# The reversed tokens of x loaded as a second input instead of copied by ScalarE

**Profiler page.** How to read it: one execution, slowest core, us unless ns; L and a number is a source line. 1 busy time by engine, 2 the same in 40 slices (tenths; PEclk the granted TensorE clock), 3 DMA queues, 4 the chain that set the end, 5 groups by cost and what they waited for, 6 DMA issues and landing times.

```text
span 173.6 us, 2519 instructions
## 1 busy us (share of the span) xinstructions
PE 164.1 (95%) x790; PEld 132.7 (76%) x790; DVE 125.2 (72%) x258; ACT 99.4 (57%) x163; POOL 79.9 (46%) x88
## 2 busy tenths in 40 slices
PE   6999995999999999999999999999999999999960
PEld 2777664757888875888888888888888888899960
DVE  1349989999999997992636989672489975341651
ACT  2350799011105319656379985768999987773320
POOL 2008699989989994990200542204009620000221
PEclk9999999999999999999999999999999999999996
DMA  4999962001000000000000000010000100000021
GB/s 118 350 309 415 364 232 60 0 4 60 0 0 4 0 0 2 0 0 4 2 0 0 0 4 0 4 57 0 0 4 2 62 0 0 0 0 4 0 94 35
DMA packets 6158, 9.49 MB, mean 55 GB/s; under 512 B 832, under 2 KB 4224, under 8 KB 6144
## 3 DMA queue, kind: packets, MB, share of 16 engines
q1 hardware_dynamic: 5712, 8.86, 14.8%
q10 hardware_dynamic: 432, 0.45, 0.9%
HBM read 8.23 MB, written 1.07 MB: 54 GB/s over the span
## 4 chain that ended last, share of the span: by engine, by line
PE 74%; DMA 6%; DVE 5%; POOL 4%; issue 3%; ACT 2%; ACTq 1%; POOLq 0%; DVEq 0%
PE psum L841 44%; PE psum L801 12%; PE psum L800 6%; POOL xs_b L405 3%; DMA kd<-in_kd 3%; DMA tok<-in_x 3%; PE psum L788 3%; DVE prod_a L597 2%; PE psum L877 2%; PE psum L775 2%; PE psum L817 2%; DVE xs_a L597 1%; DVE tok L624 1%; PE psum L809 1%; PE psum L885 1%
## 5 line engine op out<-in xcount | busy, mean ns | idle before, releaser
L841 PE MATMUL psum<-hidden,wr 128*128 128x512 f32 (+1 forms) x312 | 67.6, 372 | 0.0
L841 PEld LDWEIGHTS psum<-hidden,wr 128*128 128x128 f32 x312 | 54.2, 189 | 9.6
L656 DVE TENSOR_TENSOR hidden<-ring,hidden 128x512 fp32r<-128x512 f32 x36 | 27.0, 765 | 23.3 <-ACT hidden L543 23.3
L523 ACT ACTIVATE ring<-psum,scales 128x512 f32<-128x512 f32 x44 | 29.8, 687 | 18.8 <-PE psum L841 18.4
L543 ACT ACTIVATE hidden<-ring 128x512 fp32r<-128x512 f32 x44 | 26.7, 630 | 2.7 <-DVE ring L650 2.2
L417 POOL TENSOR_TENSOR kv<-tok,k 128x512 f32<-128x512 f32 x16 | 16.7, 1068 | 18.9 <-PE psum L801 16.5
L616 DVE TENSOR_REDUCE y<-qy 128x64 f32<-128x512 f32 x32 | 20.9, 679 | 0.1
L607 DVE TENSOR_TENSOR qy<-psum,tok 128x512 f32<-128x512 f32 x32 | 20.9, 684 | 0.0
L423 POOL TENSOR_TENSOR hidden<-ring,hidden 128x512 fp32r<-128x512 f32 x8 | 11.9, 1489 | 18.7 <-ACT hidden L543 18.7
L383 POOL TENSOR_SCALAR rstd<-mv 128x4 f32<-128x4 f32 (+1 forms) x9 | 2.5, 276 | 36.6 <-DVE mv L689 29.9
L801 PE MATMUL psum<-kv,toep 128*128 128x256 f32 x64 | 19.0, 379 | 0.0
(11 more groups left out here) (92 smaller groups left out, 239.4 us busy)
## 6 DMA issues: line engine op xcount, KB each, us to landing
w<-in_w SPq DMA_DIRECT2D x4, 704.0 KB, 8.1
toep<-lags_out SPq DMA_DIRECT2D x4, 512.0 KB, 7.4
tok<-in_x SPq DMA_DIRECT2D x4, 256.0 KB, 4.0
xT<-in_xT SPq DMA_DIRECT2D x3, 256.0 KB, 5.8
out_x<-tok SPq DMA_DIRECT2D x3, 256.0 KB, 2.0
spec<-in_spec SPq DMA_DIRECT2D x1, 385.0 KB, 5.3
xT<-in_xT SPq DMA_DIRECT2D x2, 128.0 KB, 3.9
out_x<-tok SPq DMA_DIRECT2D x2, 128.0 KB, 2.5
```

Of the source, the lines that this page charges most:

```text
L523: nc.scalar.activation(ring_of(b), src, func, scale=scale).then_inc(act_ready, 1)
L656: v.tensor_tensor(t[:, 1, b[2], :], ring_of(b), t[:, 0, b[2], :].bitcast(F32), ALU.subtract)\
L841: ins = nc.tensor.matmul(out, wt, xt, start=(i == 0), stop=(i == len(todo) - 1))
```

**Old kernel.**

| | before |
|---|---|
| median of 3 runs | 175.16 us (174.69 to 176.28) |
| profiled execution: time | 175.35 us |
| profiled execution: span | 173.6 us |
| PE busy | 164.1 us (95%) |
| DVE busy | 125.2 us (72%) |
| ACT busy | 99.4 us (57%) |
| POOL busy | 79.9 us (46%) |
| moved by DMA | 9.49 MB |
| chain that ended last | PE 74%, DMA 6%, DVE 5%, POOL 4% |

**Task.**

```python
# attention, per sequence
q, k, v = Wq u + bq, Wk u + bk, Wv u + bv            # (b, 128, 256)
k  = irfft(rfft(ssm_k_kernel, 512) * rfft(k, 512))[..., :256] + ssm_k_D * k
kv = k[:, :, None] * v[:, None]                        # 8 x 8 pairs in each of 16 groups
y  = irfft(rfft(kv, 512) * rfft(ssm_kernel, 512))[..., :256] + kv * D
y  = (q * y).sum(over the k index) @ Wo.T + bo
x  = layernorm(u + y)
# feed-forward
h  = silu(x W1 s1) * (x W2 s2)
h  = gelu(h H1 t1); h = gelu(h H2 t2)                  # 512 wide
out = layernorm(x + h W3 s3)
```

**Modification.** The host hands over a second array, the tokens of each tile in reverse order, and ScalarE's queue loads it in the same five pieces: two of them between wqkv and bqkv, three behind kd. The store of lags is issued right behind them, ahead of all of ScalarE's steps. ScalarE's five copies go; the order of the other steps is the same.

```diff
 ACT_ORDER = """
-    xrev 0-3; spe 0-3; xrev 4; k2 0; wsum 0; ...
+    spe 0-3; k2 0; wsum 0; ...
 """
...
         loads += [f"xT{i}" for i in range(len(XT_PIECES))]
+        loads += [f"xTb{i}" for i in range(len(XT_PIECES))]
...
-        back_ready = sem("back_ready")
...
         @block.scalar
         def _(act):
             act.dma_start(wqkv[:], a["wqkv"]).then_inc(loaded["wqkv"], 16)
+            for i in range(2):
+                lo, hi = XT_PIECES[i]
+                act.dma_start(xTb[:, lo:hi, :], a["xTb"][:, lo:hi, :]).then_inc(loaded[f"xTb{i}"], 16)
             act.dma_start(bqkv[:], a["bqkv"].partition_broadcast(P)).then_inc(loaded["bqkv"], 16)
             act.dma_start(lags[:, P - 1:], a["lags"]).then_inc(loaded["lags"], 16)
             act.dma_start(dcol[:], a["dd"]).then_inc(loaded["lags"], 16)
             act.dma_start(kd[P - 32:, :], a["kd"]).then_inc(loaded["kd"], 16)
+            for i in range(2, len(XT_PIECES)):
+                lo, hi = XT_PIECES[i]
+                act.dma_start(xTb[:, lo:hi, :], a["xTb"][:, lo:hi, :]).then_inc(loaded[f"xTb{i}"], 16)
+            act.wait_ge(lags_ready, 1)
+            act.dma_start(lags_out.ap(), lags[:]).then_inc(lags_stored, 16)
...
-                elif s[0] == "xrev":
-
-                    lo, hi = XT_PIECES[s[1]]
-                    act.wait_ge(loaded[f"xT{s[1]}"], 16)
-                    nc.scalar.activation(xTb[:, lo:hi, :], xT[:, lo:hi, ::-1], ACT.Copy).then_inc(back_ready, 1)
-                    if s[1] == 2:
-                        act.wait_ge(lags_ready, 1)
-                        act.dma_start(lags_out.ap(), lags[:]).then_inc(lags_stored, 16)
...
                     nc.tensor.matmul(out[:, 2 * P:], xT[:, t, :], wqkv[:, 2 * P:], start=True, stop=True)
-                    pe.wait_ge(back_ready, nth["xrev", piece])
+                    pe.wait_ge(loaded[f"xTb{piece}"], 16)
                     nc.tensor.matmul(out[:, 0:2 * P], xTb[:, t, :], wqkv[:, 0:2 * P], start=True, stop=True)\
                         .then_inc(made["qkv"], 1)
...
     arrays = {
         "xT": split.transpose(4, 2, 0, 1, 3).reshape(D, TILES, P),
+        "xTb": split.transpose(4, 2, 0, 1, 3).reshape(D, TILES, P)[:, :, ::-1],
```

More of the change, by code:

```diff
@@ L86 @@
 ACT_ORDER = """
[L87 to L96, removed]
+    spe 0-3; k2 0; wsum 0; wround 0; wsum 1-3; wround 1-3; wflag; k2 1-2; yT 0; nrm 0; yT 1; x1h 0; act 0 0 0;
+    nrm 1; hi 0 0 0; act 0 0 1; k2 3; x1h 1; hi 0 0 1; act 0 0 2-3; hi 0 0 2-3; act 1 0 0; hi 1 0 0; act 1 0 1;
+    hi 1 0 1; act 1 0 2; hi 1 0 2; act 1 0 3; yT 2; hi 1 0 3; act 2 0 0; hi 2 0 0; act 2 0 1; hi 2 0 1; act 2 0
+    2; hi 2 0 2; act 0 1 0; act 2 0 3; act 0 1 1-2; hi 2 0 3; hi 0 1 0-2; nrm 2; z 0; act 0 1 3; hi 0 1 3; act 1
+    1 0-1; yT 3; hi 1 1 0-1; act 1 1 2; hi 1 1 2; act 1 1 3; hi 1 1 3; x1h 2; act 2 1 0; hi 2 1 0; act 2 1 1;
+    nrm 3; act 2 1 2; hi 2 1 1-2; act 2 1 3; hi 2 1 3; act 0 2 0-1; x1h 3; z 1; act 0 2 2; hi 0 2 0; act 0 2 3;
+    hi 0 2 1; act 0 3 0; hi 0 2 2-3; act 0 3 1; hi 0 3 0; act 0 3 2-3; act 1 2 0; hi 0 3 1-3; hi 1 2 0; act 1 2
+    1-2; hi 1 2 1; act 1 2 3; hi 1 2 2; act 1 3 0; hi 1 3 0; hi 1 2 3; act 1 3 1; hi 1 3 1; act 1 3 2; hi 1 3 2;
+    act 1 3 3; hi 1 3 3; act 2 2 0; hi 2 2 0; act 2 2 1; hi 2 2 1; act 2 2 2; hi 2 2 2; act 2 2 3; hi 2 2 3;
+    acth 0 0; acth 1 0; z 2; acth 1 1-3; acth 0 1-3
 """
```

**Predicted.** TensorE was taken to set the end, so the start-up's delay at 30.11 us counted: extra reads of 2.7 to 3.3 us, less some 0.3, gave net +2.6 us, with kd's delay not added. Forecast 177.7 us, range 176.0 to 179.7.

**Outcome.** New time over old: 1.0134, so slower.

The changed kernel took 177.69 us (median of 10 runs, 177.06 to 179.64) against 175.81 us for the kernel before, run beside it (10 runs, 174.69 to 178.09). The ratio is 1.0134, 95% interval 1.0086 to 1.0181. Some executions of a kernel fall into a slower state; each ratio is taken from the other runs alone, so it is not exactly the quotient of the medians. The profiled execution took 177.56 us; its span is 175.8 us, against 173.6 us.

The account below looks back on a forecast made before the run.

Parts of the forecast that it names:

- the side given the highest chance: Whole kernel: slower by over 1% had chance 0.74, within 1% 0.22, faster by over 1% 0.04.
- the delay of kd: Start-up, ScalarE's queue: two issues of some 0.5 us ahead of kd move the chain to 20.29 us by about 1.0 us; not added.
- the backlog: Transfers of w, toep and x still queued, said to be drained just as the awaited x lands at 25.76 us.
- The extra bytes: Loads before x lands: 1.05 MB more reads cost 2.7 to 3.3 us; room in the first 5 us may take some 0.3.
- Nothing from the removed copies: ScalarE's start-up: removing five copies of 0.42 to 0.63 us gains nothing; the first two's sources become a second awaited load.
- Little regained later: After 30.11 us: GpSimd and VectorE feed on the same delayed work, so little of the loss returns.
- The gaps of some 2 us between 55 and 66 us: TensorE's idle gaps late in the kernel, said to be able to return a few tenths of a us.
- The strongest way not to be slower: Awaited x lands on its own latency, extra bytes displace only later weights; half of kd's 1.0 us absorbed, giving 175.7 us.

**Why the prediction was right in time and wrong in one step.**

The measured 177.69 us lies on the predicted 177.7 us and in the range, and slower was the side given the highest chance. The path to that number was half right, and that it was hit to 0.01 us is luck: 2.6 us were added to 175.16 us, while the kernel before had a median of 175.81 us beside the changed one, and the head matmuls were 2.31 us late.

**The main cause of the measured outcome.** TensorE's head matmuls need a multiply of VectorE, and VectorE does it only when its own earlier work is done and the tokens of x have landed. The change makes both late by nearly the same amount. (1) The start-up: bqkv and kd, two small loads, are issued behind two new ones. kd landed at 10.41 us instead of 8.08, and VectorE was ready for x 2.33 us later. (2) x landed at 28.14 us instead of 25.76, 2.38 us later. Two things push it: it is issued behind the same late start-up (22.61 us instead of 20.29), and 1.05 MB more is moved before it lands. Since (1) and (2) run side by side, the loss is the larger of the two and not their sum: the head matmuls started 2.31 us late, and the span grew by 2.2 us.

Each push costs time alone. With the copies kept and two loads of only 1 KB put ahead of bqkv and kd, VectorE was ready 1.57 us late, x landed 1.95 us late and the head matmuls started 1.57 us late; the kernel was 1.0045 times as long (1.0005 to 1.0086). With the copies kept and 0.79 MB of unread loads behind kd, VectorE was ready on time, x landed 2.10 us late and the head matmuls started 2.33 us late; the kernel was 1.0155 times as long. With two unread loads of 128 KB ahead of bqkv and kd it was 1.0100 times as long, but there the start-up chain ran through ScalarE's copies, which came late behind the same issues, and not through kd.

**The step that failed: the delay of kd was put at about 1.0 us and so left out as hidden beside the backlog.** It measured 2.33 us. The sum counted two issues of some 0.5 us; the issue did move by 1.14 us, but the flight grew by 1.19 us as well, from 5.49 to 6.68 us. With two loads of only 1 KB in the same places kd was 1.57 us late, and so were the head matmuls. The prediction also spoke of kd alone. bqkv had come first and had not counted, but in the changed kernel it lands late too, and VectorE's additions that need it end just 0.31 us before kd's. And the late start-up is not only beside the backlog: x is issued behind it.

**The extra bytes, put at 2.7 to 3.3 us less 0.3 us.** That they make x late is right, and the size is near, but it is not cleanly measured. x landed 2.38 us later with 1.05 MB, and 2.10 us later (27.86 against 25.76 us) with 0.79 MB that nobody used and kd on time. In the changed kernel, though, the flight of x was hardly longer (5.53 against 5.47 us), and 2.32 us of the 2.38 are its later issue. And a kernel that is the same up to 25 us, with no byte more, had x at 27.1 us. That the bytes cost time through this one wait is shown by the runs: 0.79 MB more added 3.30 us to the median (175.49 to 178.79 us) while VectorE's additions to x stood ahead of the multiplies, and 0.47 us (174.06 to 174.53 us) with the additions moved behind them. In the changed kernel itself, VectorE waits only 0.51 us for x, because it is late on its own account.

**Nothing from the removed copies.** Right for time gained: ScalarE is busy 2.7 us less and none of it shows. But the loads in place of the first two copies were not free. The second piece was copied by 5.94 us; loaded, TensorE waited for it until 8.44 us, most of which the wait for kd covered: with kd on time, at most 1.06 of the 2.33 us would have come back. With pieces 2 to 4 loaded and only the first two copied, the first multiply started at 11.71 us, against 11.76 us before.

**Little regained later.** Right: 2.31 us at the head matmuls, and 2.2 us at the end of the span. The gaps of some 2 us between 55 and 66 us that were to give a little back are not in the trace: TensorE is busy there for 11.00 of 11.00 us.

**The strongest way not to be slower: x lands on its own latency.** It did not. In the kernel before, the load of x issued at 17.02 us took 8.0 us and the one issued at 20.29 us took 5.47, so that they landed 0.7 us apart: in line behind the backlog. With kd on time and 0.79 MB more, VectorE waited 2.46 us for x instead of 0.45.

**What nobody had counted: TensorE's clock.** Undoing only the front part (the first two pieces copied again) made the kernel no faster: 178.97 us, ratio 1.0139 to the kernel before, where the changed kernel has 1.0134. Its start-up was on time, so TensorE finished its earlier work and then stood idle for 3.99 us until VectorE, which waited for x, had made the multiply. Twelve matmuls then took 4.30 us instead of 2.89, at a granted clock of 0.69 on the mean between 32 and 36 us. In the changed kernel the late start-up had filled that gap, 1.73 us of idle time, and the clock was kept.

What stays open is why the flight of kd grew by 0.72 us when almost no bytes were added ahead of it, and how the 2.38 us of x divide between its later issue and the bytes. The changed kernel with only the first two pieces loaded was not run.

**What to carry to other kernels.**

When a step waits for two things, read how long its engine was ready before the wait ended: here 0.45 us, though the chain gave 5.47 us to the transfer. That number says how soon the other path takes over; with two such paths close together, undoing one half of a change alone may give nothing. Before a copy is replaced by a load, price the load at the queue's place as well as by its bytes, and look at which instruction waits first for the last transfer: moving that one back was worth about 1% (ratio 0.9896, 0.9810 to 0.9981), and 0.79 MB more then cost 0.47 us by the medians instead of 3.30. And read a landing in more than one trace before a size is taken from it: x landed 1.4 us apart in two kernels that were the same up to there. A wait that grows may cost more than itself if it leaves TensorE idle long enough for its clock to fall.

**What the runs showed of the hardware.**

- The flight of a small load depends on its place among the others: kd, 16 KB, took 5.49 us, 6.21 us with two loads of 1 KB ahead of it, 5.8 us with two of 128 KB, and 6.68 us in the changed kernel, where three more loads are issued right behind it. The bytes ahead of it do not order these. The page "DMA: Bandwidth & Descriptors" of the Trainium skill, section "Issuing engines are not separate DMA queues", says that transfers from all issuing engines run on the same 16 DMA engines and interleave. The traces agree: SyncE's four loads of w took 8.1 and 8.8 us on the median in the two kernels without extra loads, and 9.7 to 10.5 us in the three with 0.79 MB more issued by ScalarE behind kd.
- The issue of a load does not always take the same time: kd's took 0.44 us before, 0.78 us with two loads of 1 KB ahead of it and 0.91 us in the changed kernel, where it is the seventh on its queue. What slows it is not shown.
- With 0.79 MB of unread loads, after 3.98 us of idle time TensorE's granted clock fell to 0.57 on the mean of the next 4 us, and twelve matmuls took 1.44 us more. In the changed kernel, after 1.73 us, it did not fall.
